# Expert feed-forward of a two-layer decoder: 64-row plain fp32 tiles, resident weights, one-hot dispatch and register-addressed weight copies

### What does this kernel compute?

```python
def _swiglu_stacked(x, w1, b1, w2, b2, w3, b3):      # D = 256, H = 512
    p1 = jnp.einsum('btd,ndh->nbth', x, w1) + b1[:, None, None, :]
    p2 = jnp.einsum('btd,ndh->nbth', x, w2) + b2[:, None, None, :]
    glu = jax.nn.silu(p1) * p2
    return jnp.einsum('nbth,nhd->nbtd', glu, w3) + b3[:, None, None, :]
scores = jax.nn.softmax(x @ gate_w + gate_b, axis=-1)
weights, indices = jax.lax.top_k(scores, K)          # E, S, K = 8, 2, 2
routed_all = _swiglu_stacked(x, rw1, rb1, rw2, rb2, rw3, rb3)
out_bted = jnp.transpose(routed_all, (1, 2, 0, 3))
gathered = jnp.take_along_axis(out_bted, indices[..., None], axis=2)
routed = jnp.sum(weights[..., None] * gathered, axis=2)
shared = _swiglu_stacked(x, sw1, sb1, sw2, sb2, sw3, sb3).mean(axis=0)
return shared + routed
```

### What was edited?

The routed experts are computed in plain fp32 in 23 tiles of 64 rows (8 of the experts, 15 spare), with no split of their weights; the shared experts keep the three passes. All eight experts' weights are loaded whole into SBUF: four of them during the cross attention, four at the start of the second block. Rows are brought in by a product: VectorE builds a one-hot matrix of slots for four tiles, and TensorE multiplies the tokens (high and low part) by it. For a spare tile the owner's index is read into a register, and VectorE copies the owner's w1 and w2, ScalarE its w3, from the resident weights to one of two fixed buffers. The tiles' results are computed transposed, turned in pairs by TensorE, and stored. One shared expert comes first and the whole second one after the tiles, beside the splits of layer 1's weights. Gate logits are computed with tokens on the partitions, with two fp32 matmuls for each half of the channels. In the next stage, GpSimd sets one of two buffers only after the norm. The diff is cut to its core.

```diff
 FH = 512
 KF = FH // P
-TILE = 2 * P
-NSPARE = 3
+TILE = P // 2
+NSPARE = 15
 NTILES = NE + NSPARE
 SLOTS = NTILES * TILE
+WEX = 2 * KD * FH + KF * D
...
+                ahead.token_high(act, b)
 
...
+    def load_experts(self, sp):
+        for e in range(EARLY_EXPERTS):
+            sp.dma_start(self.resident[:, e, :], self.k.dram["moe_w"][NSH + e]).then_inc(self.early_loaded, 16)
...
+    def token_high(self, act, b):
+        if b < NB - 1:
+            act.wait_ge(self.xn_done, b + 1)
+        return act.activation(self.xt_hi[:, b, :], self.xn[:, b, :], ACT.Copy)
...
+        def load_expert(e):
+            sp.dma_start(resident[:, e, :], dram["moe_w"][NSH + e]).then_inc(late_loaded[(e - EARLY_EXPERTS) // 2], 16)
+
+        def load_next(i):
+            sp.dma_start(next_raw[i][:], dram["attn1_w"][NEXT[i]]).then_inc(next_loaded[i], 16)
+
+        def store_rows(q):
+            n = min(P, SLOTS - q * P)
+            sp.wait_ge(yrow_done, q + 1)
+            sp.dma_start(ahead.outs[q * P:q * P + n, :], yrow[q % 2][0:n, :]).then_inc(y_stored[q % 2], 16)
+
+        load_expert(4)
+        load_expert(5)
+        load_next(0)
+        load_next(1)
+        sp.wait_ge(shared_down, 1)
+        load_expert(6)
+        load_expert(7)
+        for q in range(NPAIRS):
+            store_rows(q)
+            if q == NPAIRS - 3:
+                sp.wait_ge(px_done, NGROUPS)
+                load_next(2)
+        sp.wait_ge(w12_done, NSPARE)
+        sp.wait_ge(w3_done, NSPARE)
...
+        def low_part(h):
+            pool.wait_ge(ghi_done, h + 1)
+            pool.tensor_tensor(g_lo[0][:, h, :], g[0][h % 2][:], g_hi[0][:, h, :].bitcast(F32), ALU.subtract).then_inc(glo_pool, 1)
+
+        low_part(2)
+        low_part(3)
...
+        def gate_tile(t):
+            u = unit_of(t)
+            buffers_read(u)
+            if t == NE:
+                act.wait_ge(bias_done, NSPARE)
+            act.wait_ge(up_done, u + 1)
+            for f in range(KF):
+                bias = b12[:, NSH + t, f:f + 1] if t < NE else b12_spare[:, t - NE, f:f + 1]
+                last = act.activation(ts[t % 2][:, f, :], p1[u % 2][:, f * TILE:(f + 1) * TILE], ACT.Silu, bias=bias)
+            last.then_inc(silu_done, 1)
+
+        def rows_in(n):
+            if n > 1:
+                act.wait_ge(up_done, unit_of(GROUP * (n - 1)))
+            act.wait_ge(px_done, n + 1)
+            act.activation(xg[n % 2][:], x_bank, ACT.Copy).then_inc(xg_done, 1)
+
+        def results(t):
+            act.wait_ge(tile_down, t + 1)
+            if t // 2 > 0:
+                act.wait_ge(turn_done, t // 2)
+            n = t % 2
+            act.activation(ys[:, :, n * TILE:(n + 1) * TILE], y_bank[:, :, n * TILE:(n + 1) * TILE], ACT.Copy).then_inc(ys_done, 1)
+
+        def load_owner(i):
+            act.wait_ge(owners_done, 1)
+            owners.append(act.value_load(owner_row[0:1, i:i + 1], min_val=0, max_val=NE - 1))
+
+        def copy_down(i):
+            if i == 0:
+                act.wait_ge(shared_down, 1)
+                for loaded in late_loaded:
+                    act.wait_ge(loaded, 32)
+            if i >= 2:
+                act.wait_ge(tile_down, NE + i - 1)
+            act.activation(w3[i % 2][:].unsqueeze(1), resident[:, bass.ds(owners[i], 1), O3:], ACT.Copy).then_inc(w3_done, 1)
+
+        def next_high(i, j):
+            if i == 0 and j == 0:
+                act.wait_ge(w12_done, NSPARE)
+            if i == 3 and j == 0:
+                act.wait_ge(yrow_done, NPAIRS)
+            act.wait_ge(next_loaded[i], 16)
+            act.activation(half(k.attn1_hi[NEXT[i]], j), half(next_raw[i], j), ACT.Copy).then_inc(next_hi, 1)
+
+        ahead.token_high(act, NB - 1).then_inc(token_hi, 1)
         act.wait_ge(step, 3)
...
+            act.activation(hi1[:, ahead.piece(n)], ahead.raw[1][:, ahead.piece(n)], ACT.Copy).then_inc(hi1_done, 1)
+            if n == 0:
+                gate_shared(0, 0)
+        gate_shared(0, 1)
+        hidden_hi(0, 0)
+        hidden_hi(0, 1)
+        gate_shared(0, 2)
+        hidden_hi(0, 2)
+        gate_shared(0, 3)
+        hidden_hi(0, 3)
+        rows_in(0)
+        for t in range(NTILES):
+            gate_tile(t)
+            if t % GROUP == 0 and t // GROUP + 1 < NGROUPS:
+                rows_in(t // GROUP + 1)
+            if t > 0:
+                results(t - 1)
+            for i in (2 * t, 2 * t + 1):
+                if i < NSPARE:
+                    load_owner(i)
+            if 0 <= t + 1 - NE < NSPARE:
+                copy_down(t + 1 - NE)
+        next_high(0, 0)
+        gate_shared(1, 0)
+        results(NTILES - 1)
+        next_high(0, 1)
+        hidden_hi(1, 0)
+        gate_shared(1, 1)
+        next_high(1, 0)
...
+            NL = ahead.levels.shape[1]
             dve.wait_ge(pos_done, 1)
-            link(dve.tensor_scalar(full[:], count_bank, float(TILE), None, ALU.is_gt))
-            link(dve.tensor_tensor(pairs[:], full[:].unsqueeze(1).broadcast_to([P, NE, NE]), ahead.upto[:], ALU.mult))
+            link(dve.tensor_tensor(full[:], count_bank.unsqueeze(2).broadcast_to([P, NE, NL]),
+                                   ahead.levels[:].unsqueeze(1).broadcast_to([P, NE, NL]), ALU.is_gt))
+            link(dve.tensor_reduce(extra[:], full[:], AX.X, ALU.add))
+            link(dve.tensor_tensor(pairs[:], extra[:].unsqueeze(1).broadcast_to([P, NE, NE]), ahead.upto[:], ALU.mult))
             link(dve.tensor_reduce(spares[:], pairs[:], AX.X, ALU.add))
             dve.tensor_tensor(by_batch(place_of[:]), by_batch(rank_bank), per_batch(ahead.first_slot[:]), ALU.add).then_inc(step, 1)
             done[0] += 1
-            link(dve.tensor_tensor(moved[:], spares[:], ahead.shift[:], ALU.add))
+            link(dve.scalar_tensor_tensor(moved[:], extra[:], -float(TILE), spares[:], ALU.mult, ALU.add))
+            link(dve.tensor_tensor(moved[:], moved[:], ahead.shift[:], ALU.add))
             link(dve.scalar_tensor_tensor(by_batch(far[:]), by_batch(rank_bank), float(TILE), per_batch(moved[:]), ALU.is_ge, ALU.mult))
             link(dve.tensor_tensor(place_of[:], place_of[:], far[:], ALU.add))
             link(dve.tensor_tensor(picked[:], ones[:], place_of[:].unsqueeze(1).broadcast_to([P, 2, NB * NE]), ALU.mult))
             link(dve.tensor_reduce(slot[:], picked[:].rearrange("p c (b e) -> p (c b) e", b=NB), AX.X, ALU.add))
+            link(dve.tensor_tensor(near[:], slot[:].unsqueeze(1).broadcast_to([P, NGROUPS, 2 * NB]),
+                                   ahead.group_at[:].unsqueeze(2).broadcast_to([P, NGROUPS, 2 * NB]), ALU.subtract))
             dve.tensor_scalar(slot_row[:], slot[:], 1.0, None, ALU.mult).then_inc(slots_done, 1)
 
...
+        def places(n, batches):
+            if n > 0:
+                dve.wait_ge(px_done, n)
+            for b in batches:
+                dve.tensor_scalar(place[:, b, :], ahead.count_up[:], near[:, n, b:b + 1], None, ALU.is_equal).then_inc(step, 1)
+                done[0] += 1
+            dve.wait_ge(step, done[0])
+            for b in batches:
+                last = dve.scalar_tensor_tensor(place[:, b, :], ahead.count_up[:], near[:, n, NB + b:NB + b + 1],
+                                                place[:, b, :].bitcast(F32), ALU.is_equal, ALU.add)
+            if b == NB - 1:
+                last.then_inc(place_done, 1)
...
+        def product_tile(t):
+            u = unit_of(t)
+            if t - 1 > 0:
+                dve.wait_ge(tile_down, t - 1)
+            dve.wait_ge(silu_done, u + 1)
+            for f in range(KF):
+                n = KF + f
+                bias = b12[:, NSH + t, n:n + 1] if t < NE else b12_spare[:, t - NE, n:n + 1]
+                last = dve.scalar_tensor_tensor(tg[t % 2][:, f, :], p2[u % 2][:, f * TILE:(f + 1) * TILE], bias,
+                                                ts[t % 2][:, f, :], ALU.add, ALU.mult)
...
+        def spare_bias(i):
+            owners.append(dve.value_load(owner_row[0:1, i:i + 1], min_val=0, max_val=NE - 1))
+            dve.tensor_copy(b12_spare[:, i:i + 1, :], b12[:, bass.ds(owners[i] + NSH, 1), :]).then_inc(bias_done, 1)
+
+        def copy_up(i):
+            if i == 0:
+                dve.wait_ge(shared_down, 1)
+                for loaded in late_loaded:
+                    dve.wait_ge(loaded, 32)
+            if i >= 2:
+                dve.wait_ge(up_done, unit_of(NE + i - 2) + 1)
+            dve.tensor_copy(w12[i % 2][:].unsqueeze(1), resident[:, bass.ds(owners[i], 1), 0:O3]).then_inc(w12_done, 1)
+
+        def rows_out(q):
+            n = min(P, SLOTS - q * P)
+            dve.wait_ge(turn_done, q + 1)
+            if q // 2 > 0:
+                dve.wait_ge(y_stored[q % 2], 16 * (q // 2))
+            dve.tensor_scalar(yrow[q % 2][0:n, :], row_bank[0:n, :], 1.0, None, ALU.mult).then_inc(yrow_done, 1)
+
+        def low1(n):
+            dve.wait_ge(hi1_done, n + 1)
+            s = ahead.piece(n)
```

(248 more changed lines are left out.)

570 lines of the change are left out of this document (147 added, 423 removed).

### What did one profiled run look like?

The page is one execution under the profiler, slowest core; times in us unless marked ns, Lnnn a source line. Parts: engine busy times, 40 slices in busy tenths (PEclk is TensorE's granted clock), DMA queues, the critical chain, the costliest instruction groups (busy, mean ns, idle before and its releaser), DMA issues.

```text
span 472.6 us, 6933 instructions; the slowest of 8 cores (458.5 to 472.6 us)
## 1 busy us (share of the span) xinstructions
PE 406.2 (86%) x2454; PEld 339.2 (72%) x2454; DVE 314.5 (67%) x645; ACT 238.0 (50%) x431; POOL 122.6 (26%) x142
## 2 busy tenths in 40 slices
PE   2989999997897899999997706999999799999674
PEld 1847777775575899999897504778889577999332
DVE  5673576562980877788773438577895988766594
ACT  3660047751650876877773301662444663655263
POOL 4360112210481232345452536010031400000000
PEclk9975899985997999999999956999999999999889
DMA  7990000002285588888853164000102400000001
GB/s 163 299 277 2 0 2 1 0 2 89 69 244 156 148 270 267 229 267 263 278 173 90 45 144 178 2 0 1 45 2 85 182 1 1 1 2 0 0 0 46
DMA packets 23589, 47.58 MB, mean 101 GB/s; under 512 B 4474, under 2 KB 14340, under 8 KB 23172
## 3 DMA queue, kind: packets, MB, share of 16 engines
q1 hardware_dynamic: 21396, 40.32, 29.1%
q0 software_dynamic: 2160, 6.83, 4.3%
HBM read 39.80 MB, written 7.34 MB: 100 GB/s over the span
## 4 chain that ended last, share of the span: by engine, by line
PE 42%; DVE 15%; issue 6%; DMA 5%; POOL 5%; ACT 3%; POOLq 0%; DVEq 0%; ACTq 0%
PE c_p L113 4%; PE c_p L115 4%; PE c_p L114 4%; PE d_pj L113 2%; PE e_sc L2138 2%; PE d_pj L114 2%; PE d_pj L115 2%; POOL moe_rows L1013 2%; PE e_pj L113 2%; PE c_pw L113 2%; PE e_pj L114 2%; PE e_pj L115 2%; DMA cy_yg<-moe_outs,c_slot_row 2%; PE c_pw L114 2%; PE c_pw L115 2%
## 5 line engine op out<-in xcount | busy, mean ns | idle before, releaser
L1039 POOL TENSOR_TENSOR ct_tg_lo<-c_g,ct_tg_hi 128x512 fp32r<-128x512 f32 x22 | 32.4, 1471 | 52.6 <-ACT ct_tg_hi L1076 52.5
L573 PEld LDWEIGHTS ab_po<-ab_v,ab_wt 128*128 128x128 f32 x128 | 21.4, 237 | 11.8 <-issue 10.5
L113 PE MATMUL c_p<-c_t_hi,ca_w_hi 128*128 128x256 f32 x96 | 28.8, 300 | 0.0
L113 PE MATMUL c_pw<-c_w_hi,ct_tg_hi 128*128 128x256 f32 x88 | 25.3, 287 | 3.5 <-POOL ct_tg_lo L1039 3.5
L115 PE MATMUL c_p<-c_t_hi,ca_w_lo 128*128 128x256 f32 x96 | 28.2, 294 | 0.0
L114 PE MATMUL c_p<-c_t_lo,ca_w_hi 128*128 128x256 f32 x96 | 28.2, 294 | 0.0
L113 PE MATMUL c_p<-c_t_hi,c_w_hi 128*128 128x256 f32 x80 | 23.2, 290 | 2.0 <-DVE c_w_lo L941 2.0
L114 PE MATMUL c_pw<-c_w_lo,ct_tg_hi 128*128 128x256 f32 x88 | 24.9, 283 | 0.0
L115 PE MATMUL c_pw<-c_w_hi,ct_tg_lo 128*128 128x256 f32 x88 | 24.9, 282 | 0.0
L1212 DVE SCALAR_TENSOR_TENSOR c_g<-c_p,ca_b,c_s 128x256 f32<-128x256 f32 x32 | 13.9, 475 | 15.0 <-ACT c_s L1068 15.0
L563 PE MATMUL ab_ring<-ab_qm,ab_kt 128*128 128x512 f32 x32 | 22.2, 790 | 0.8 <-issue 0.8
(11 more groups left out here) (438 smaller groups left out, 1333.2 us busy)
## 6 DMA issues: line engine op xcount, KB each, us to landing
ca_raw<-in_moe_w SPq DMA_DIRECT2D x32, 512.0 KB, 11.6
ca_raw<-in_attn_w SPq DMA_DIRECT2D x8, 512.0 KB
moe_rows<-ca_xn SPq DMA_DIRECT2D x1, 2816.0 KB, 19.7
ca_xn<-moe_rows SPq DMA_DIRECT2D x11, 256.0 KB
moe_outs<-c_yrow SPq DMA_DIRECT2D x11, 256.0 KB
es_wall<-in_L_xattn_Wkv SPq DMA_DIRECT2D x1, 1024.0 KB, 6.9
fw_w_raw<-in_L_ffn_w_gate SPq DMA_DIRECT2D x1, 1024.0 KB, 4.9
fw_w_raw<-in_L_ffn_w_up SPq DMA_DIRECT2D x1, 1024.0 KB, 7.0
```

Source lines behind the costliest of these rows:

```text
L113: e.matmul(out, w_hi, x_hi, start=first, stop=False)
L573: last = pe.matmul(po_heads[b % 2][:, h, 0:H0E + 1], wt[:, b % 2, h, :], v1[:, b, h, :], start=True, stop=True)
L1039: pool.tensor_tensor(lo, g[u % 2][:], hi.bitcast(F32), ALU.subtract).then_inc(glo_done, 1)
```

### How long did it take before?

| stretch (us) | what runs | PE busy | DVE busy | ACT busy | POOL busy | granted clock | DMA GB/s |
|---|---|---|---|---|---|---|---|
| 60 to 88 | cross attention | 27.41 | 19.11 | 17.86 | 6.71 | 1.00 | 1 |
| 100 to 110 | end of the attentions, barrier | 5.87 | 4.77 | 2.33 | 1.10 | 0.61 | 0 |
| 110 to 125 | gate, first shared expert | 13.95 | 7.57 | 7.61 | 1.53 | 0.80 | 70 |
| 125 to 147 | rest of the shared work, scatter of the rows | 17.21 | 15.99 | 9.30 | 15.99 | 0.99 | 211 |
| 147 to 206 | tiles of 256 rows | 57.54 | 40.37 | 40.82 | 16.59 | 0.95 | 226 |
| 216 to 252 | tiles, spare ones among them | 33.68 | 27.82 | 27.75 | 19.32 | 1.00 | 209 |
| 252 to 281 | second shared expert, gather of the results | 15.55 | 7.73 | 4.77 | 11.58 | 0.86 | 114 |
| 281 to 294 | first norm of layer 1 | 7.01 | 11.11 | 0.60 | 7.36 | 0.63 | 162 |

### What happened to the run time?

The edit cost 5.3% of the run time.

The changed kernel took 498.18 us (median of 5 runs, 496.19 to 504.99) beside 471.28 us for the kernel before. The ratio is 1.053, 95% interval 1.047 to 1.059: slower, where 434 us had been forecast. The ratio is taken over the faster executions of each kernel alone, so it is not the quotient of the two medians.

A forecast was written before the change was run, and what follows sets the result against it. TensorE was taken to set the tile stage's pace, with VectorE about as loaded. The sum was 470.7 - 37 (earlier first sum) - 3 (norm) = 431 us, put at 434 us for register reads, range 418 to 456 us.

The forecast's parts named there:

- the tile's 24 `matmul` calls: Tile stage, TensorE: 24 plain fp32 matmuls at no more than 0.11 us each, 2.6 us a tile.
- 83 us: Tile stage: 23 tiles at 3.6 us each, engines handing over in turn within a tile.
- That 64 columns cost no more than 128: Tile matmuls: 64 columns should cost no more than a plain fp32 transpose with 128 columns, 0.11 us.
- Hand-overs, copies and register reads: Tile stage: hand-overs within 3.6 us a tile, weight copies about 1.2 us, register reads possibly some 10 us in all.
- VectorE's four products of a tile: Tile stage, VectorE: four operations at 64 columns, estimated at 0.27 us each, 1.1 us a tile.
- The start without scatter and reload: Before the tiles: first tile starts near 138 us instead of 147.82 us, 10 us earlier.
- The tail: After the tiles: from their end near 221 us to the first sum into the residual near 242 us.
- The norm: Layer 1's norm, 5.40 us on VectorE beside GpSimd's fills: 3 us less with the fill moved behind it.
- The clock: Rival, tile stage: TensorE granted 1.2 GHz, about 6 us a tile, ending near 486 us; slower by over 1% had 0.07.

### Why was the prediction wrong?

The changed kernel took 498.18 us where 434 us was forecast and 471.28 us measured before.

**Main cause: plain fp32 matmuls are two instructions each, so a tile of 64 rows costs 5.36 us of TensorE and not 2.6 us.** This is the step that failed. The prediction took the tile's 24 `matmul` calls as 24 instructions, at the 0.11 us that a plain fp32 transpose of 128 columns takes. A transpose is one instruction; the changed kernel's trace shows 32 for the 16 up calls (3.57 us) and 16 for the 8 down calls (1.79 us). The pace of 0.11 us was right, the number was half. With one-instruction fp32r operands in the spare tiles, the 16 up calls took 1.76 us and the 8 down calls 0.81 us while the clock was full. The trace of the kernel before already showed it:

```profile
L573 PE MATMUL ab_po<-ab_v,ab_wt 128*128 128x17 f32 x128 | 19.3, 286 | 0.5 <-DVE ab_wt L464 0.5
...
L1389 PE MATMUL c_po<-c_yrow,ca_b 32*128 32x512 f32 x4 | 2.5, 758 | 0.0
```

The bias product over two output halves (line 1389) stands as x4 where the loop makes 2 calls, and line 573's product as x128 where 16 units of 4 heads make 64.

Work per row makes the loss plain. Before, 72 instructions of 0.12 us, 8.64 us, served a tile of 256 rows, 34 ns a row of the tile; after, 48 of 0.11 us, 5.36 us, serve 64 rows, 84 ns a row. The tiles have fewer rows in all, 23 x 64 = 1,472 against 11 x 256 = 2,816, but 23 x 5.36 = 123 us still exceeds 11 x 8.64 = 95 us. Both serve the same 1,024 useful rows (512 tokens, 2 experts each), so a useful row costs 120 ns against 93 ns. Row products, biases, turns of results and 3 us of shared products between the last tiles bring the tile stage to 139.7 us on core 0, against 106.7 us before. The prediction had 83 us; the doubled instructions alone add 23 x 2.76 = 63 us to it, and the 10 us that it had set aside for hand-overs were not needed.

**That 64 columns cost no more than 128: right.** With 128 columns in the up matmuls the 32 instructions took 3.63 us, with 32 columns 3.49 us at full clock, against 3.57 us with 64. The Trainium skill ("TensorE: Matmul & The Clock Gate", section "LDWEIGHTS (loading the stationary operand)") puts a weight load at its columns divided by 1.2, in ns; for 128 columns that is an estimate of 107 ns by the page. The trace agrees at full clock: 3.57 us / 32 = 0.112 us an instruction. At a granted 0.50 to 0.52 it was 0.21 us (6.77 us / 32). That the load of the weights is what sets the price rests on this agreement; no run here changed the columns of the weights. What the runs show is that fewer passing columns buy nothing below 128.

**Hand-overs, copies and register reads: mis-sized, but harmless.** The prediction added about 0.4 us a tile for hand-overs, and 3 us of a possible 10 us for register reads. With the weight copies cut to one column and the register reads taken out, the tile's matmuls kept 3.57 and 1.73 us. VectorE's four products of a tile, put at 1.1 us, took 0.86 us. VectorE was busy for 59.9 of the 140 us from 130 to 270 us, ScalarE for 46.7 us and TensorE for all of it. Since TensorE's tile was twice as long as assumed, everything else fitted under it.

**The start without scatter and reload: right in kind, 6.8 us instead of 10 us.** The first tile began at 130.1 us against 136.9 us on the same core. Part of the shortfall is the same error again: the gate's 16 plain fp32 calls with 8 columns are 32 instructions, and with 0.50 granted after the barrier, the 1.2 GHz level, they took 6.97 us.

**The tail: right, from a row read wrongly.** The prediction had 21 us from the tiles' end to the first sum into the residual. The sum whose time it took from the kernel before, 279.38 us on the slowest core, is the second of four; the first starts at 271.54 us there. To the second sum the changed kernel took 20.5 us on core 0 (290.31 us), to the last 27 us, against 24 us to the last in the kernel before. **The norm: right in kind, larger than the 3 us taken off.** VectorE's 5.4 us beside GpSimd's fill became one of two operations that take 0.73 us together, and from the last batch's sum to the end took 185.3 us against 191.3 us.

**The clock: named as the way to the other side, and it is a second cause, on the slowest cores.** In the profiled execution two cores were granted 0.50 for 43 us within the tiles, with TensorE busy throughout, and ended 20 us behind the others, at 502.7 and 501.9 against 482.0 us on core 0. In each of the five timed executions the slowest core was at 494 us or more and the median core at 482 to 483 us. Three of the five had no core beyond 497 us, and where their slowest core lost its 12 to 14 us is not shown. Two cores of other runs that ended at 493 and 494 us had lost their time in the attentions, granted 0.50 to 0.52 from 30 to 50 us. In the kernel before, clock drops also part the cores, from 458.5 to 472.6 us, so only a part of the 27 us is owed to it: the median core lost about 20 us (463.0 us over seven executions of the kernel before, 482.8 us over five after). The prediction priced this rival at about 6 us a tile and 486 us in all, near the 482.8 us of the median core, but by luck: that core's tiles ran at full clock, and 48 instructions of 0.11 us cost what 24 of 0.22 us would have. The prediction held against the rival that the cross attention kept 1.00 with 17-column matmuls, and noted that those are mixed with wide ones; the tiles have few wide ones.

The number of instructions that the prediction assumed would not have been enough by itself. With one instruction a call in the spare tiles and 64 columns, the granted clock fell to 0.59 there and core 0 ended at 470.9 us. With 128 columns it stayed at 0.92 on core 0, which ended at 449.9 us, while another core fell to 0.53 for 27 us and ended at 459.4 us. With 32 columns in plain fp32 it was 0.52 for 204 us and the kernel took 598.15 us.

### What carries over to other kernels?

Count a matmul's instructions in the profile (the x of its group against the calls in the loop) before pricing it by another operation: here plain fp32 had two where a transpose had one. Below 128 columns such a matmul got no cheaper, so tiles cut smaller to save padding paid for each instruction again; compare schemes by time per useful row, 93 ns before against 120 ns after here. And ask of a stream of short matmuls whether the clock will hold: halving the columns of the same instructions made this kernel 100 us slower.

### What did the runs show of the hardware that was not expected?

The granted clock of TensorE fell without any idle time on it. The table has the clock that was granted in stretches of the tiles, on all eight cores.

| matmuls of the tiles | stretch (us) | granted clock |
|---|---|---|
| plain fp32, 32 columns | 150 to 350 | 0.52 to 0.53 on all eight |
| plain fp32, 64 columns | 130 to 260 | 0.99 to 1.00 on six, 0.83 on two (0.50 for 43 us of it) |
| plain fp32, 128 columns up, 64 down | 130 to 265 | 1.00 on all eight |
| one-instruction fp32r in the spare tiles, 64 columns | 190 to 250 | 0.50 to 0.59 on all eight |
| one-instruction fp32r in the spare tiles, 128 columns | 190 to 232 | 0.92 to 0.96 on seven, 0.67 on one |

Within each operand type the wider matmuls went with the higher clock. But the same program gave both levels on different cores in two of the five rows, so what decides it stays open. The Trainium skill ("TensorE: Matmul & The Clock Gate", section "What's actually happening") says that the lower level is the default and that activity releases it. A TensorE that is busy by the profile did not release it here: with 32 columns it was busy for 204 of 204 us and was granted 0.52.

The Trainium skill ("FP8 and Floating Point Precision", section "TensorE Precision Notes") gives true fp32 four passes through the array. The count of instructions shows two for each call, and no run here separates passes inside one instruction.
